# Written-out rounds, pairs staged in ten steps, and sums cleared by VectorE in a two-layer relational and one equivariant graph convolution

### What does this kernel compute?

```python
def _rgcn_conv(x, src, dst, edge_type, edge_weight, W, root, bias):
    xj = x[src]
    m = sum((edge_type == r)[:, None] * (xj @ W[r]) for r in range(4))
    m = m * edge_weight[:, None]
    return segment_sum(m, dst, num_segments=6250) + x @ root + bias

h = relu(layernorm(x))
h1 = relu(_rgcn_conv(h, src, dst, type, ew, W1, root1, b1))      # layer one
x = x + _rgcn_conv(h1, src, dst, type, ew, W2, root2, b2)        # layer two
h = relu(layernorm(x))
# the convolution: w comes from edge_attr_10 through two small products with a relu between
y = linear(h)                        # blocks of 32 channels: one scalar, three of a vector
g = y[src]
msg = (wA*g0*sh0, wD*sum(g1*sh1), wB*g0*sh1, wC*g1*sh0)
mid = segment_sum(msg, dst, 6250)
x = x + linear(h) + 0.5 * linear(mid)
```

### What does the change do?

- The relational rounds are no longer loops: all 43 rounds of a layer are written out, on every engine but GpSimd. A batch builds its counts over 12 slots instead of 11.
- The sums of a counted batch are added over 8 slots of the next batch (4 for the last batch), not all in one slot.
- A pair's stages are called in ticks, one per slot: three ticks in layer one, ten in layer two, from the round's second slot on. Stages of neighbouring pairs overlap.
- The last three node blocks are one stage, with a table buffer of its own.
- GpSimd's three clearings are gone. VectorE clears a pair's part of the second half of ACC in tick 6, and in six of the stages also a piece of 1067 columns of the first half.
- Integer scratch moves into ARENA.

```diff
@@ -66,10 +66,11 @@
 HEAD_BODIES = 6
 HEAD_TILES = HEAD_BODIES * BODY_TILES
 PHASES = ((3, 12, 4, HEAD_TILES // 2), (2, 16, 3, 0))
-BATCH_ROUNDS = 5
-BATCH_SLOTS = BATCH_ROUNDS * BODY
-BUILD_SLOTS = 11
+BATCH_SLOTS = 20
+BUILD_SLOTS = 12
 SUM_SLOTS = 7
+ADD_SLOTS = 8
+LAST_ADD_SLOTS = 4
 HEAD_COLS = max(batch * R * width for width, batch, _, _ in PHASES)
 P_HEAD = 256
 SWAP = 16
...
@@ -79,6 +80,11 @@
 PAIR = 2
 PAIR_COLS = PAIR * P
 PAIRS = -(-NODE_STS // PAIR)
+LAST = PAIRS - 2
+STAGES = LAST + 1
+LAST_BLOCKS = NODE_STS - LAST * PAIR
+ZERO_COLS = -(-PAIRS * PAIR_COLS // (LAST - SWAP - 1))
+ZEROS = STAGES + LAST - SWAP - 1
 OUT_STEPS = N // PAIR_COLS
 OUT_REST = N - OUT_STEPS * PAIR_COLS
 LAG = 26
...
+
+
+def batches():
+
+    m, done = 0, 0
+    for width, batch, turns, tile in PHASES:
+        for turn in range(turns):
+            yield m, m * BATCH_SLOTS, width, batch, tile + turn * batch, done
+            m, done = m + 1, done + batch
+
+
+BATCHES = sum(turns for _, _, turns, _ in PHASES)
+assert BATCHES * BATCH_SLOTS + LAST_ADD_SLOTS <= (FIRST_STAGE + SWAP) * BODY
+assert FIRST_STAGE + LAST == ROUNDS
+
+
+def share(k, slots, count):
+
+    return range(k * count // slots, (k + 1) * count // slots)
+
+
+def pair_of(q):
+    return q + 1 if q < SWAP else q if q > SWAP else 0
 FAST_TILES = FAST_STS * ST_TILES
...
@@ -376,59 +406,51 @@
 
             return e.value_load(NBR[0:1, 2:3], min_val=ROUNDS, max_val=GEN_BODIES)
 
-        def rgcn_loop(e, nb, body, stages, after, head=None, first=None):
-
-
-            def slots(i, fast, stage=None):
-                at = body(i, fast)
-                for s in range(BODY):
-                    at(s)
-                    if stage is not None:
-                        stages(s, *stage)
+        def rgcn_loop(e, nb, body, stages, ticks, after, head=None, first=None):
+
+
+            def stage(q, b, late, blocks=PAIR):
+                for tick in range(ticks):
+                    stages(tick, q, b, GEN_BODIES, blocks, late)
+
+            def due(slot):
+                for q in range(STAGES):
+                    tick = slot - ((FIRST_STAGE + q) * BODY + 1)
+                    if 0 <= tick < ticks:
+                        stages(tick, q, pair_of(q), FIRST_STAGE + q, PAIR if q < LAST else LAST_BLOCKS,
+                               SWAP < q < LAST)
 
             with e.If(nb > FAST_BODIES):
                 if first is not None:
                     first(False)
                 with e.Fori(0, GEN_BODIES) as i:
-                    slots(i, False)
+                    at = body(i, False)
+                    for s in range(BODY):
+                        at(s)
                 after(GEN_BODIES, False)
                 with e.Fori(0, SWAP) as q:
-                    for s in range(BODY):
-                        stages(s, q, q + 1)
-                for s in range(BODY):
-                    stages(s, SWAP, 0)
-                with e.Fori(SWAP + 1, PAIRS) as q:
-                    for s in range(BODY):
-                        stages(s, q, q)
+                    stage(q, q + 1, False)
+                stage(SWAP, 0, False)
+                with e.Fori(SWAP + 1, LAST) as q:
+                    stage(q, q, True)
+                stage(LAST, LAST, False, LAST_BLOCKS)
                 settle(e)
             with e.If(nb < GEN_BODIES):
                 if first is not None:
                     first(True)
-                begin, tiles, batches = 0, 0, 0
-                for width, batch, count, tile in PHASES:
-                    with e.Fori(0, count) as m:
-                        for rr in range(BATCH_ROUNDS):
-                            i = m * BATCH_ROUNDS + (begin + rr)
-                            at = body(i, True)
-                            for s in range(BODY):
-                                at(s)
-                                if head is not None:
-                                    head(rr * BODY + s, width, batch, m * batch + tiles, m * batch + tile,
-                                         m + batches, i * BODY + s)
-                                if begin >= FIRST_STAGE:
-                                    stages(s, i - FIRST_STAGE, i - (FIRST_STAGE - 1), i)
-                    begin += count * BATCH_ROUNDS
-                    tiles += count * batch
-                    batches += count
-                for i in range(begin, FIRST_STAGE + SWAP + 1):
-                    q = i - FIRST_STAGE
-                    slots(i, True, (q, q + 1 if q < SWAP else 0, i))
-                with e.Fori(FIRST_STAGE + SWAP + 1, ROUNDS) as i:
-                    slots(i, True, (i - FIRST_STAGE, i - FIRST_STAGE, i))
+                end = ROUNDS * BODY
+                for i in range(ROUNDS):
+                    at = body(i, True)
+                    for s in range(BODY):
+                        at(s)
+                        if head is not None:
+                            head(i * BODY + s)
+                        due(i * BODY + s)
+                for slot in range(end, end + 2):
+                    due(slot)
                 after(ROUNDS, True)
-                with e.Fori(ROUNDS - FIRST_STAGE, PAIRS) as q:
-                    for s in range(BODY):
-                        stages(s, q, q)
+                for slot in range(end + 2, end + 2 + ticks):
+                    due(slot)
                 settle(e)
...
@@ -629,13 +653,6 @@
             gathers(0, table_h[0])
             gathers(1, table_h[1])
 
-            pool.wait_ge(ht_ready[1], PAIRS)
-            pool.wait_ge(h_add[1], HEAD_TILES)
-            nc.gpsimd.memset(ACC[:, 0, :], 0.0).then_inc(s_zero[0], 1)
-            pool.wait_ge(s_sum, TAIL)
-            nc.gpsimd.memset(ACC[:, 1, 0:TAIL * PAIR_COLS], 0.0).then_inc(s_zero[1], 1)
-            pool.wait_ge(s_sum, PAIRS)
-            nc.gpsimd.memset(ACC[:, 1, TAIL * PAIR_COLS:NODES], 0.0).then_inc(s_zero[1], 1)
             gathers(2, table_y)
 
...
-            def table_2_stages(s, q, b, i=None):
-
-                x1 = X[:, ds(b * PAIR, PAIR), :]
+                    if blocks == LAST_BLOCKS:
+                        nc.vector.memset(ACC[:, 1, NODE_STS * P:NODES], 0.0)
+                    nc.vector.tensor_scalar(ACC[:, 1, pair_cols(b, blocks)], PS[:, B_ROOT, 0:blocks * P], BIAS[:, 1:2],
+                                            None, ALU.add).then_inc(r_ev[1], 1)
+
+            def table_2_stages(tick, q, b, ready, blocks, late):
+
+                x1 = X[:, ds(b * PAIR, blocks), :]
 
                 def rows(bank):
-                    return PS[:, bank, 0:PAIR_COLS].rearrange("p (c f) -> p c f", f=F)
-
-                if s == 1:
+                    return PS[:, bank, 0:blocks * P].rearrange("p (c f) -> p c f", f=F)
+
+                if tick == 2:
                     v.wait_ge(x_mm, q + 2)
                     nc.vector.tensor_tensor(x1, x1, rows(B_UP), ALU.add).then_inc(x_ev, 1)
                     v.wait_ge(x_ev, q + 2)
                     settle(v)
-                    statistics(1, q, b * PAIR, PAIR)
-                    scale_and_shift(1, q, b * PAIR, PAIR)
-                if s == 3:
+                    statistics(1, q, b * PAIR, blocks)
+                if tick == 4:
+                    scale_and_shift(1, q, b * PAIR, blocks)
+                if tick == 6 and ready < GEN_BODIES:
+                    end = b * PAIR_COLS + blocks * P if q < LAST else NODES
+                    nc.vector.memset(ACC[:, 1, b * PAIR_COLS:end], 0.0).then_inc(s_zero, 1)
+                    if late:
+                        nc.vector.memset(ACC[:, 0, ds((q - (SWAP + 1)) * ZERO_COLS, ZERO_COLS)], 0.0
+                                         ).then_inc(s_zero, 1)
+                if tick == 9:
                     v.wait_ge(r_mm[2], q + 1)
                     nc.vector.tensor_tensor(x1, x1, rows(B_ROOT), ALU.add).then_inc(r_ev[2], 1)
+                    if ready == GEN_BODIES and blocks == LAST_BLOCKS:
+                        v.sem_inc(s_zero, ZEROS - 1)
...
@@ -936,35 +965,45 @@
                         add_products(n, k, fast)
...
+                def head(slot):
+                    for m, start, width, batch, tile, done in batches():
+                        k = slot - start - BATCH_SLOTS
+                        slots = ADD_SLOTS if m + 1 < BATCHES else LAST_ADD_SLOTS
+                        if 0 <= k < slots:
+                            add_head(share(k, slots, batch), slot, m, width, tile, done)
+                        k = slot - start
+                        if 0 <= k < BUILD_SLOTS:
+                            for a in share(k, BUILD_SLOTS, batch):
+                                head_onehots(done + a, tile + a, width)
+
+                def head_onehots(count, t, width):
+                    ring = count % 2
+                    v.wait_ge(h_pc[n], count * 2 + 2)
+                    nc.vector.tensor_scalar(HLO[:, ring, :], IOTA[:, 0:P], HLOW[:, t:t + 1], None, ALU.is_equal)
```

(165 more changed lines are left out.)

127 lines of the change are left out of this document (40 added, 87 removed).

### What does the profiler show before the change?

One profiled execution on the slowest core, in us unless ns is written; L12 is line 12 of the kernel. 1 busy time (PEld: TensorE's weight loads), 2 busy tenths in 40 slices (PEclk: granted clock), 3 DMA queues, 4 the chain that ended last, 5 costly groups with the idle time before them and its releaser, 6 DMA issues.

```text
span 2868.4 us, 54769 instructions
## 1 busy us (share of the span) xinstructions
PE 2221.4 (77%) x13558; PEld 1824.5 (64%) x13558; DVE 1683.1 (59%) x5821; ACT 901.9 (31%) x2568; POOL 2067.3 (72%) x2183
## 2 busy tenths in 40 slices
PE   2877778687766776877767766498898898999997
PEld 1666657676655565666756765366676666667676
DVE  6554455455433444554565644567777777777776
ACT  4222222132111221222332322234444444444443
POOL 3777777777776677777766777477777777777775
PEclk9998998999977889999998977779989989999998
DMA  8222222222242222222222222122222222222223
GB/s 224 60 53 53 52 53 57 59 60 59 60 107 52 52 53 53 53 53 52 61 54 54 54 59 58 29 56 57 56 57 57 56 57 57 57 56 57 56 57 85
DMA packets 112448, 176.16 MB, mean 61 GB/s; under 512 B 39210, under 2 KB 73080, under 8 KB 112234
## 3 DMA queue, kind: packets, MB, share of 16 engines
q0 software_dynamic: 70032, 145.37, 20.1%
q1 hardware_dynamic: 42282, 29.47, 3.6%
HBM read 161.52 MB, written 17.26 MB: 62 GB/s over the span
## 4 chain that ended last, share of the span: by engine, by line
POOL 29%; issue 27%; PE 24%; DVE 7%; DMA 6%; DVEq 3%; ACT 3%; ACTq 0%; POOLq 0%; SPq 0%
POOL GT L625 29%; PE PS L1453 6%; PE PS L1324 5%; PE PS L1342 4%; DMA GT<-table_y,STAGE 3%; PE PS L1366 2%; DMA GT<-table_h,STAGE 2%; DVE ACC L883 2%; PE PS L1419 2%; PE PS L1424 2%; DVE ACC L959 1%; DVEq L878 1%; DVE OH L933 1%; DVEq L863 1%; PE PS L1305 1%
## 5 line engine op out<-in xcount | busy, mean ns | idle before, releaser
L625 POOL DMA_INDIRECT GT<-table_h,STAGE x1376 | 1307.2, 950 | 481.6 <-issue 413.2
L625 POOL DMA_INDIRECT GT<-table_y,STAGE x784 | 739.9, 944 | 249.3 <-issue 225.8
L1342 PE MATMUL PS<-OH,GT 128*128 128x128 f32 x2752 | 573.5, 317 | 307.1 <-DMA GT<-table_h,STAGE 204.3
L1342 PEld LDWEIGHTS PS<-OH,GT 128*128 128x128 f32 x2752 | 437.5, 211 | 412.3 <-DMA GT<-table_h,STAGE 269.7
L883 DVE TENSOR_TENSOR ACC<-ACC,PS 128x32 f32 x1392 | 262.2, 188 | 605.8 <-PE PS L1324 411.8
L1162 ACT ACTIVATE SS<-PS 128x512 f32<-128x512 f32 x344 | 205.4, 597 | 1258.7 <-PE PS L1342 1258.7
L1453 PE MATMUL PS<-OH,ARENA 128*128 128x128 f32 x3136 | 449.7, 303 | 93.3 <-DVE ARENA L1013 93.3
L1453 PEld LDWEIGHTS PS<-OH,ARENA 128*128 128x128 f32 x3136 | 416.2, 214 | 119.6 <-DVE ARENA L1013 118.7
L1324 PE MATMUL PS<-SS,WREL 128*128 128x128 f32 x2768 | 430.1, 305 | 27.2 <-DVE ACC L883 24.3
L933 DVE TENSOR_SCALAR OH<-IOTA,V 128x128 f32<-128x128 f32 x1376 | 393.6, 359 | 51.2 <-issue 43.8
L1324 PEld LDWEIGHTS PS<-SS,WREL 128*128 128x128 f32 x2768 | 388.1, 217 | 44.3 <-DVE ACC L883 37.6
(11 more groups left out here) (141 smaller groups left out, 1784.3 us busy)
## 6 DMA issues: line engine op xcount, KB each, us to landing
GT<-table_h,STAGE POOLq DMA_INDIRECT x1376
GT<-table_y,STAGE POOLq DMA_INDIRECT x784
basis_t<-in_basis SPq DMA_DIRECT2D x1, 4000.0 KB
ARENA<-basis_t SPq DMA_DIRECT2D x200, 20.0 KB
table_h<-ACC SPq DMA_DIRECT2D x25, 128.0 KB
table_y<-TB SPq DMA_DIRECT2D x25, 128.0 KB, 1.8
out_x<-X SPq DMA_DIRECT2D x1, 2944.0 KB
X<-in_x SPq DMA_DIRECT2D x3, 768.0 KB, 11.6
```

The source lines that it names most:

```text
L625: pool.indirect_dma_start(out=GT[:, s * ST_TILES + j, :], out_offset=None, in_=table, in_offset=IDX(ap=STAGE[:, s, j:j + 1], axis=0)).then ...
L1342: last = nc.tensor.matmul(PS[:, B_OUT + s % 2, j * P:(j + 1) * P], rows, OH[:, s % 2, j, :], start=True, stop=True)
```

### What were the times without the change?

| what | value |
|---|---|
| median of three runs | 2875.01 us |
| the profiled execution's own time | 2870.17 us |
| its span | 2868.4 us |
| GpSimd (POOL) busy | 2067.3 us (72%) |
| TensorE (PE) busy | 2221.4 us (77%) |
| VectorE (DVE) busy | 1683.1 us (59%) |
| ScalarE (ACT) busy | 901.9 us (31%) |
| gathers of line 625 for the relational layers | 1376, 950 ns each |
| gathers of line 625 for the convolution | 784, 944 ns each |
| chain that ended last | POOL 29%, issue 27%, PE 24%, DVE 7%, DMA 6% |

### What did the forecast say?

The prediction took GpSimd's gathers to bound the kernel nearly everywhere; savings of 16 + 2 + 19 us made 37, perhaps a few more at layer one's start, and it forecast 2836 us, range 2818 to 2862.

### Did it help?

The edit saved 1.7% of the run time.

| | before | after |
|---|---|---|
| median | 2874.16 us (4 runs, 2870.46 to 2879.03) | 2824.69 us (4 runs, 2821.81 to 2826.53) |
| ratio after/before | | 0.9826, 95% interval 0.9808 to 0.9844 |
| profiled execution's span | 2868.4 us | 2820.0 us |
| instructions on the page | 54769 | 48925 |

The gain is clear of noise and 10.5 us larger than the 39 us that the prediction counted with (2836 against 2875). These are lines of the page after: the header, part 1, the chain and the two groups of gathers.

The account below looks back on a forecast made before the run.

Parts of the forecast that it names:

- GpSimd's gathers bound the kernel, and only its idle time can be won: Whole kernel: 2160 gathers need about 2690 of 2868 us; only what keeps GpSimd idle between gathers moves the time.
- its 37 us: Sum of expected savings: 16 in the second relational layer, 2 at the turn to it, 19 at the turn to convolution.
- Layer two gives back 16 us because stages and sums are spread over slots: Second relational layer: 26 gathers waited 28.4 us for staged indices; ten-slot steps and two sums per slot save about 16.
- The turn to layer two saves 2 us, by merging the last pairs: Turn from layer one to two, 15.43 us idle: one step of three blocks replaces two pairs, saving some 2 us.
- The turn to the convolution saves 19 us, 9.8 by moving the clearing and 7 or 8 by merging the last pairs: After layer two's last gather, 46 us: clearing earlier, merging, and the preceding pair's overlap (minus 2 to plus 4) save 19.
- The clearing holds up a small VectorE operation for 10 us: Turn to the convolution: tiny VectorE operation lasts 10.04 us while GpSimd clears, neighbours under 0.2; earlier VectorE clearing saves about 9.8.
- The rival, that a long straight program stalls its engines and the time is about 2925 us: Written-out rounds on four engines: loading stalls some 0.25 us in each of 344 slots, less the 37; slower given 0.06.
- The convolution is unchanged: End of the kernel: the tail after the last convolution gather was said to be unchanged.
- The few microseconds expected at the start of layer one: Start of layer one: a few microseconds that may come on top of the 37 us sum.

### Why was the prediction right in size and wrong in cause?

The prediction said 2836 us, in a range of 2818 to 2862; the kernel took 2824.69. The main cause of the gain is that the relational rounds are written out: with that part alone the kernel took 2827.79 us, 46.7 of the 49.5 us, and taking back the spread of the counted sums or the spread of the pairs' stages changed nothing that can be told from noise. Only the clearing, given back to GpSimd in the changed kernel, cost something: 4.8 us.

- **GpSimd's gathers bound the kernel, and only its idle time can be won: right.** Six stretches cut at the gathers give the whole difference of the spans, 48.4 us; 42.4 of it lies in layer two and in the turn to the convolution, the two places from which the prediction expected 35 of its 37 us.
- **Layer two gives back 16 us because stages and sums are spread over slots: the size was near (20.2 measured), the cause was wrong.** This is the step that failed. With all sums of a batch in one slot the changed kernel took 2823.95 us, and with a pair's stages in the four slots of one round 2825.18, both as fast as the change. With both bunched as before and only the loops written out, layer two took 863.0 us, against 862.8 after the whole change and 883.0 before. In loop code VectorE had, at the end of a batch, 6.2 us of sums and then 2.88 us of idle time at the jump back, and the last pair's norm chain (the small operations that make its norm) took 3.57 us instead of 2.41 written out; a gather then waited 7.10 us. That these together outlasted the gathers in flight is read from the trace. Spreading alone, in loop code, was not run, so what is shown is that it is not needed once the loops are written out. That 16 us came near 20.2 was luck as far as the cause goes: the prediction took most of the 20 us that gathers were seen to wait, and that limit held whatever removed the waits.
- **The loops themselves were given no gain at all.** That term was left out of the sum, though the idle time with no releaser at the loop's end stood in the trace; written out, they gave 46.7 us. Without jumps but with most addresses still worked out in registers, the kernel took 2852.96 us, 21 us less than the kernel before, and the register work that was left held the other 25. The split is rough: this kernel's runs went from 2846.45 to 2858.47 us, and it kept only 4092 of the 5857 instructions that the loops add. The Trainium skill, "Runtime: NRT & Kernel Launch", section "Instruction fetch mechanics", says that a taken branch to code outside the prefetched window forces a fetch before execution goes on, and that straight code is streamed ahead. The trace agrees: VectorE's idle time without a releaser ahead of its one-hots in layer two was 20.0 us in 19 places before, 4.7 us in 13 places with the jumps gone and registers kept, and 0.2 us in one place written out. That this idle time was code being fetched is the page's reading; no run separates the fetch from the jump.
- **The turn to layer two saves 2 us, by merging the last pairs: right in size**, 3.1 measured, but 1.7 of it came with written-out rounds alone (14.66 us from gather to gather, against 16.37 before and 13.25 after the change), which leaves 1.4 for the merging and the rest.
- **The turn to the convolution saves 19 us, 9.8 by moving the clearing and 7 or 8 by merging the last pairs: the size was near (22.2), the split was wrong.** With rounds written out and both the clearing and the separate pairs left as before, the turn fell from 47.2 to 26.65 us. With only the batch loops written out, and the turn's own code untouched, it fell to 32.1. The turn had been long because the engines reached it late: the last pair within the rounds began its norm chain 0.5 us before the last gather, against 8.4 us with the batch loops out, so that the clearing caught it. The merging, the overlap and VectorE's clearing are left with 1.6 us between them. So here too the near size was luck.
- **The clearing holds up a small VectorE operation for 10 us: right, and it is no fixed price.** In the changed kernel with the clearing back on GpSimd, that operation, one of the norm chain, took 10.46 us and the turn 5.8 us more: the pair's steps, spread over ten slots, begin the chain only 0.25 us before the last gather, and the clearing catches it. In the old kernel with the rounds written out the chain was over before the clearing began, which met additions and, at its very end, the next chain, whose operation took 0.40 us instead of 0.17.
- **The rival, that a long straight program stalls its engines and the time is about 2925 us, did not come.** After the change both relational layers were shorter than before (869.4 and 862.8 us from first to last gather, against 871.0 and 883.0), and no gather of layer two waited over 0.3 us.
- **The convolution is unchanged: right.** From its first gather to the end it took 999.6 us, against 999.9. The few microseconds expected at the start of layer one were 1.0 before the first gather and 1.6 in the layer.

What stays open: whether spreading the sums or the stages would have mended layer two if the loops had stayed; what merging the last pairs and overlapping the stages give each by itself; and how jumps and register work share the gain exactly, since the kernel with registers held constants in the last turn of each loop and spread over 12 us from run to run. The trace is of one of its two shorter executions (2847.96 us), in which the chain started 8.2 us before the last gather; why the other two took 10 us more is not known.

### What carries over to other kernels?

When a queue of gathers bounds a kernel, ask of each other engine not how busy it is but how far behind it can fall before the queue runs dry. In this kernel loop code cost VectorE twice, by register instructions, which showed between small operations that wait for each other, and by idle time at the jump back, and neither counts as busy: look for idle time with no releaser at loop ends and for sequencer rows before spreading work over slots. A lag built up in one stage is paid at the next barrier, so a change in the stage may shorten a turn whose code it never touched; try the parts one at a time before giving the gain to the one that looks cleverest.

### What did the runs show of the hardware?

- The idle time of VectorE at the jump back depended on the loop: 2.88 to 3.47 us at the five jumps back of the batch loops in layer two, whose body is 20 slots (15.8 of the 20.0 us), and 0.32 us ahead of the one-hots of the later loop of one round per turn (at 1751.96 us in the trace before).
- VectorE's TENSOR_SCALAR on a tile of 128x2 took 10.04 and 10.46 us beside GpSimd's two clearings and ended with them, while TENSOR_TENSOR operations that add a PSUM operand to ACC kept their 0.19 us beside the same clearing. The Trainium skill, "SBUF — State Buffer", section "Who interferes with whom", says that `tensor_scalar` can enter a mode that needs the port pair shared with GpSimd, which is then locked for a whole instruction, and that `tensor_tensor` has no such mode. The trace agrees: 10.46 us against 0.19, and the operation was held through both clearings, 5.67 and 5.03 us.
- In the timeline the first five small operations of the norm chain start 0.12 to 0.26 us apart in loop code and 0.07 to 0.12 us apart written out; the chain from the addition to the shift took 3.57 us in the last pair before (1858.10 to 1861.67 us), and 2.41 us written out (1816.11 to 1818.52). In the kernel without jumps both stand in one trace: 3.58 us with registers and 2.42 with constants.
- Register instructions did not lengthen the larger operations: four one-hots of 128x128 in a row took 1.11 us with a register instruction of 96 ns ahead of each, and 1.11 us without.
